# Mixed transformer stack on one core: the last layer's token routing moved inside the mLSTM loop

### What is the reference?

```python
x = x + _L1_attn_ref(_layernorm(x, axis=-1), ...)        # mLSTM, 4 heads
x = x + 0.5 * _L1_ffn_ref(_layernorm(x, axis=-1), ...)   # top 2 of 8 experts

def _L1_ffn_ref(x, w_gate, w_g, w_u, w_d):
    scores = x @ w_gate
    topk_scores, topk_idx = jax.lax.top_k(scores, K)
    topk_probs = jax.nn.softmax(topk_scores, axis=-1)
    gating = jnp.sum(jax.nn.one_hot(topk_idx, E, dtype=topk_probs.dtype) * topk_probs[..., None], axis=-2)
    hidden = jax.nn.silu(jnp.einsum('bsd,edm->ebsm', x, w_g)) * jnp.einsum('bsd,edm->ebsm', x, w_u)
    expert_out = jnp.einsum('ebsm,emd->ebsd', hidden, w_d)
    return jnp.einsum('bse,ebsd->bsd', gating, expert_out)
```

### What does the change do?

Ranking gets a PSUM bank inside the loop: rounds 0 to 2 rank into bank 3, which is that of the fourth head's scores, in steps 16, 24 and 32. ACT copies the bank (128 x 476) to SBUF, paging reads the copy, and PE's next score matmul of head 3 waits for the copy. `choose` now stands in steps 12 to 17, 20 to 25 and 28 to 33, two pieces in most of them; `page` in steps 18 to 20, 26 to 28 and 34 to 36, two pieces in each. POOL sends one tile of round 0 in each of steps 21 to 31 and the last five in step 32; round 1's go in steps 33 to 36, four in each. Rounds 2 and 3 are sent behind the loop, as before. The semaphore `score_kept` is renamed `kept_out` and counts these copies too.

```diff
@@ -477,7 +477,21 @@
 
     def rank_bank(self, r):
 
-        return self.sh.banks[4 if self.run else 7 if r < self.EARLY else 6]
+        if not self.run:
+            return self.sh.banks[7 if r < self.EARLY else 6]
+        return self.sh.banks[3 if r < self.EARLY else 4]
+
+    def ranks(self, r):
+
+        if self.run and r < self.EARLY:
+            return self.later_ranks
+        return self.rank_bank(r)[:, 0:(self.RT + 1) * self.PAIRS]
+
+    def keep_ranks(self, act, r):
+        n = self.ROUNDS * self.run + r
+        act.wait_ge(self.ranked, n + 1)
+        need(act, self.slot_done, n)
+        act.activation(self.later_ranks, self.rank_bank(r)[:, 0:(self.RT + 1) * self.PAIRS], ACT.Copy).then_inc(self.kept_out, 1)
 
     def turns(self, m, ring):
 
@@ -840,9 +852,11 @@
         pg = lambda c: self.pg[:, c, :]
         n0, n1, nb0, nb1 = self.n[:, r, :], self.n[:, r + 1, :], self.nb[:, r, :], self.nb[:, r + 1, :]
         d0, d1 = self.d1[:, r, :], self.d1[:, r + 1, :]
-        rk = self.rank_bank(r)[:, 0:(RT + 1) * G].rearrange("p (t g) -> p t g", g=G)
+        rk = self.ranks(r).rearrange("p (t g) -> p t g", g=G)
         wide = lambda t: t.unsqueeze(1).to_broadcast([P, RT, G])
         dve.wait_ge(self.ranked, n + 1)
+        if self.run and r < self.EARLY:
+            dve.wait_ge(self.kept_out, B + r + 1)
         link(dve.tensor_tensor(n1, n0, rk[:, RT, :], ALU.add))
         link(dve.tensor_scalar(pg(0), n1, float(P) / 2 - 0.5, 1.0 / P, ALU.add, ALU.mult))
         dve.tensor_scalar(pg(2), nb0, float(P), None, ALU.mult)
@@ -2060,7 +2074,11 @@
 
 
     TRI = T + P
-    ROUTED = 12, 22
+    CHOSEN = tuple((f, f, f + 1, f + 1, f + 2, f + 2, f + 3, f + 3, f + 4, f + 4, f + 5) for f in (12, 20, 28))
+    TANH_AT, RANK_AT = (14, 22, 30), (16, 24, 32)
+    PAGED = ((18, 18, 19, 19, 20, 20), (26, 26, 27, 27, 28, 28), (34, 34, 35, 35, 36, 36))
+    SENT = {**{s: (0, s - 21, s - 20) for s in range(21, 32)}, 32: (0, 11, 16), 33: (1, 0, 4), 34: (1, 4, 8), 35: (1, 8, 12),
+            36: (1, 12, 16)}
     ROWS_BEFORE = 8 * B * LAYERS.count("choice")
     SERIES = 8
     THR = 5
@@ -2103,6 +2121,7 @@
         self.n8 = f("n8", [P, 2, 6, TP * NH])
         self.hv, self.d, self.sq, self.hn, self.hg = (f(n, [P, 2, TP, C]) for n in ("hv", "d", "sq", "hn", "hg"))
         self.hT = f("hT", [P, 2, T])
+        self.ranks = f("ranks", [P, (Top2.RT + 1) * Top2.PAIRS])
         mem.at = max(end, mem.at)
         bk = sh.banks
         self.ps, self.pq, self.pvo, self.pav, self.pm = bk[0:4], bk[4], bk[5], bk[6], bk[7]
@@ -2209,6 +2228,8 @@
             need(pe, self.ct_done, NH * b)
             rows = [slice(DH * h, DH * h + DH) for h in range(NH)]
             for h, k in enumerate(rows):
+                if h == NH - 1 and b - 1 in self.RANK_AT:
+                    pe.wait_ge(self.after.kept_out, B + self.RANK_AT.index(b - 1) + 1)
                 pe.matmul(self.ps[h][:, 0:T], self.ks[k, u, 0:P], self.qs[k, u, :], start=True, stop=True)
             for h, k in enumerate(rows):
                 pe.matmul(self.ps[h][:, T:T + P], self.ks[k, u, P:T], self.qs[k, u, P:T], start=True,
@@ -2252,14 +2273,10 @@
             if inside(s):
                 for h in range(NH):
                     attend(s, u, h)
-            if s == B:
-                self.after.rank(pe, 0)
+            if s in self.RANK_AT:
+                self.after.rank(pe, self.RANK_AT.index(s))
             if inside(s - 3):
                 turn_back(s - 3, 1 - u)
-            if s == B + 1:
-                self.after.rank(pe, 1)
-            if s == B + 3:
-                self.after.rank(pe, 2)
 
         pe.wait_ge(sh.consts, sh.N_CONSTS)
         turn_first(0, 0)
@@ -2326,17 +2343,16 @@
                 vo(s + 1, 1 - u)
             if inside(s + 2):
                 decay(s + 2, u)
-            for r, first in enumerate(self.ROUTED):
-                if s == first + 5:
-                    self.after.gate_tanh(act, r)
+            if s in self.TANH_AT:
+                self.after.gate_tanh(act, self.TANH_AT.index(s))
             if inside(s - 3):
                 hT(s - 3, 1 - u)
             if inside(s - 1):
                 square(s - 1, 1 - u)
             if inside(s):
                 avc(s, u)
-            if s == B + 1:
-                self.after.gate_tanh(act, 2)
+            if s in self.RANK_AT:
+                self.after.keep_ranks(act, self.RANK_AT.index(s))
 
         self.norm.scalar(act, 0, 0)
         self.norm.scalar(act, 1, 1)
@@ -2492,20 +2508,14 @@
                 variance(s - 2, u)
             if inside(s - 4):
                 self.moments_next(dve, s - 4, u)
-            if s == self.ROUTED[0] - 1:
+            if s == self.CHOSEN[0][0] - 1:
                 self.after.first_counts(dve)
-            for r, first in enumerate(self.ROUTED):
-                if s == first:
-                    self.choosing = self.after.choose(dve, r)
-                if first <= s < first + self.after.CHUNKED:
-                    next(self.choosing, None)
-            if s == B:
-                self.after.whole(self.after.page(dve, 0))
-            if s == B + 1:
-                self.after.whole(self.after.page(dve, 1))
-                self.after.whole(self.after.choose(dve, 2))
-            if s == B + 3:
-                self.after.whole(self.after.page(dve, 2))
+                self.parts = [[part(dve, r) for part in (self.after.choose, self.after.page)] for r in range(len(self.CHOSEN))]
+            if s >= self.CHOSEN[0][0]:
+                for parts, chosen, paged in zip(self.parts, self.CHOSEN, self.PAGED):
+                    for part, places in zip(parts, (chosen, paged)):
+                        for _ in range(places.count(s)):
+                            next(part, None)
 
         def gate_weights(b):
             if b == 0:
@@ -2565,12 +2575,8 @@
                 scale(s - 2, u)
             if inside(s - 5):
                 self.scale_next(pool, s - 5, 1 - u)
-            if s == B:
-                self.after.send_rows(pool, 0)
-            if s == B + 1:
-                self.after.send_rows(pool, 1, 0, 8)
-            if s == B + 2:
-                self.after.send_rows(pool, 1, 8)
+            if s in self.SENT:
+                self.after.send_rows(pool, *self.SENT[s])
 
         sh.start(pool, self.x0)
         causal(0, 0)
@@ -2684,7 +2690,7 @@
             elif kind == "mlstm":
                 mem.at = above_top2
                 layer = Mlstm(sh, "mlstm", mem)
-                first["top2"].later_scores = layer.score
+                first["top2"].later_scores, first["top2"].later_ranks = layer.score, layer.ranks[:, :]
                 assert first["top2"].big <= layer.dead_end
             first[kind] = layer
             layers.append((layer, n, 0))
```

More of the change, by code:

```diff
@@ L444, in __init__ @@
         s = lambda n: sh.sem(f"{tag}_{n}")
-        self.route, self.gap_done, self.tanh_done, self.score_kept = s("route_steps"), s("gap_done"), s("tanh_done"), s("score_kept")
+        self.route, self.gap_done, self.tanh_done, self.kept_out = s("route_steps"), s("gap_done"), s("tanh_done"), s("kept_out")
         self.chosen, self.ranked = s("chosen"), s("ranked")
@@ L513, in slot_tensor @@
         if s > self.LAST_DOWN and s % 2 and inside(b):
-            pe.wait_ge(self.score_kept, b)
+            pe.wait_ge(self.kept_out, b)
             self.slot_score(pe, s).then_inc(self.scored, 1)
@@ L543, in slot_keep @@
             act.activation(self.kept[:, r % 2, TP * i:TP * i + TP, :], self.psc.rearrange("p (t e) -> p t e", t=TP),
-                           ACT.Copy).then_inc(self.score_kept, 1)
+                           ACT.Copy).then_inc(self.kept_out, 1)
     def slot_scalar(self, act, s):
@@ L549, in slot_scalar @@
             act.wait_ge(self.xT_ready, self.turned + b + 1)
-            need(act, self.score_kept, b - 1)
+            need(act, self.kept_out, b - 1)
             act.activation(self.xT[:, b % 2, :], self.pt[:, 0:T], ACT.Copy).then_inc(self.xT_done, 1)
@@ L773, in choose @@
             sc = self.kept[:, r % 2, :, :]
-            dve.wait_ge(self.score_kept, self.RB * (r + 1))
+            dve.wait_ge(self.kept_out, self.RB * (r + 1))
         else:
@@ L826, in choose @@
         dve.scalar_tensor_tensor(out=col(GATES + 1, r), in0=tk(15), scalar=0.25, in1=tk(12), op0=ALU.mult, op1=ALU.max)
-    CHUNKED = 10
     def whole(self, part):
```

### Where does the old version spend its time?

How to read it: one execution, slowest core, us unless ns; L and a number is a source line. 1 busy time by engine, 2 the same in 40 slices (tenths; PEclk the granted TensorE clock), 3 DMA queues, 4 the chain that set the end, 5 groups by cost and what they waited for, 6 DMA issues and landing times.

```text
span 1671.0 us, 38909 instructions
## 1 busy us (share of the span) xinstructions
PE 1440.5 (86%) x10269; PEld 1331.9 (80%) x10269; DVE 1309.7 (78%) x3982; ACT 1077.6 (64%) x2728; POOL 1060.7 (63%) x1680
## 2 busy tenths in 40 slices
PE   8799999879966999989749999685999992299996
PEld 8699999868855999978639999684888871199995
DVE  7789999779987888998877777544788885577774
ACT  4588888747735888867626767484777740067674
POOL 7528888676652244465668666541788887776665
PEclk9999999989987999999959999856999885599998
DMA  6111100390001100010312221131222201222210
GB/s 202 52 33 33 32 31 27 89 222 1 1 1 52 38 28 33 26 43 21 128 40 85 68 63 52 31 87 67 89 77 77 76 26 41 64 79 64 65 49 9
DMA packets 93273, 96.29 MB, mean 58 GB/s; under 512 B 12072, under 2 KB 75709, under 8 KB 92576
## 3 DMA queue, kind: packets, MB, share of 16 engines
q1 hardware_dynamic: 83168, 76.70, 15.9%
q0 software_dynamic: 9920, 17.35, 3.1%
HBM read 63.75 MB, written 33.78 MB: 58 GB/s over the span
## 4 chain that ended last, share of the span: by engine, by line
PE 71%; DVE 11%; POOL 5%; issue 5%; ACT 5%; DMA 1%; SPq 0%; POOLq 0%; DVEq 0%; ACTq 0%
PE banks L669 6%; PE banks L656 4%; PE banks L647 4%; PE banks L649 3%; PE banks L648 3%; PE banks L1314 3%; PE banks L1327 3%; PE banks L1315 3%; PE banks L1316 3%; PE banks L1328 3%; PE banks L1329 3%; PE banks L1354 3%; POOL rt_rows L969 3%; PE banks L1851 2%; PE banks L1852 2%
## 5 line engine op out<-in xcount | busy, mean ns | idle before, releaser
L1585 DVE TENSOR_TENSOR choice_hlo<-choice_h,choice_hhi 128x512 fp32r<-128x512 f32 x256 | 177.7, 735 | 24.8 <-ACT choice_hhi L1434 24.0
L1426 ACT ACTIVATE choice_h<-banks 128x512 f32<-128x512 f32 x256 | 152.4, 600 | 64.5 <-PE banks L1316 46.5
L933 DVE SCALAR_TENSOR_TENSOR top_h<-top_silu,top_xs,banks 128x176 f32<-128x176 f32 x364 | 128.6, 395 | 55.6 <-ACT top_silu L722 55.5
L969 POOL DMA_INDIRECT rt_rows<-X,top_slot x128 | 130.2, 1017 | 45.8 <-issue 35.9
L722 ACT ACTIVATE top_silu<-banks,top_xs 128x352 f32<-128x352 f32 x182 | 100.9, 554 | 87.4 <-PE banks L649 87.4
L1314 PE MATMUL banks<-choice_xin_hi,ec_w_hi 128*128 128x256 f32 x512 | 149.8, 293 | 4.8 <-ACT choice_xin_lo L1419 3.6
L1327 PE MATMUL banks<-choice_hhi,ec_w_hi 128*128 128x256 f32 x512 | 147.2, 288 | 5.0 <-DVE choice_hlo L1585 4.5
L1434 ACT ACTIVATE choice_hhi<-choice_h 128x512 fp32r<-128x512 f32 x256 | 146.5, 625 | 0.0
L1315 PE MATMUL banks<-choice_xin_lo,ec_w_hi 128*128 128x256 f32 x512 | 145.9, 285 | 0.0
L1316 PE MATMUL banks<-choice_xin_hi,ec_w_lo 128*128 128x256 f32 x512 | 145.7, 284 | 0.0
L1328 PE MATMUL banks<-choice_hlo,ec_w_hi 128*128 128x256 f32 x512 | 144.3, 282 | 0.0
(11 more groups left out here) (348 smaller groups left out, 5332.2 us busy)
## 6 DMA issues: line engine op xcount, KB each, us to landing
choice_token_row<-choice_tokens SPq DMA_DIRECT2D x64, 256.0 KB, 3.1
mlstm_run_row<-mlstm_run SPq DMA_DIRECT2D x32, 512.0 KB, 3.5
rt_rows<-rt_blank SPq DMA_DIRECT2D x2, 6188.0 KB, 37.1
top_xs<-rt_rows SPq DMA_DIRECT2D x182, 68.0 KB
X<-in_x SPq DMA_DIRECT2D x8, 512.0 KB, 6.9
ec_stage<-in_ec_w SPq DMA_DIRECT2D x2, 2048.0 KB, 12.4
X<-rt_y SPq DMA_DIRECT2D x8, 512.0 KB, 7.0
rt_rows<-X,top_slot POOLq DMA_INDIRECT x128, 2.3
```

The costliest lines, as they stand in the source:

```text
L969: pool.indirect_dma_start(d.region[self.run], bass.IndirectOffsetOnAxis(ap=self.slot[:, t:t + 1], axis=0), self.sh.rows[:, t, :], None).th ...
L1585: dve.tensor_tensor(flat(self.hlo), self.h[:, c, :], flat(self.hhi).bitcast(F32), ALU.subtract).then_inc(self.hlo_done, 1)
```

### What were the times without the change?

| what | us |
|---|---|
| median of 3 runs (lowest to highest) | 1675.41 (1675.09 to 1676.08) |
| the profiled execution: its own time / its span | 1672.77 / 1671.0 |
| mLSTM loop, step of sequence s, steady (1206.66 to 1240.81 is 5 steps) | 6.83 |
| last matmul of attention (L2226) | ends near 1369.2 |
| POOL: sends of round 0 | 1383.45 to 1403.8 |
| POOL: sends of round 1, in two halves of 8 | 1407.95 to 1417.9, 1419.35 to 1429.3 |
| POOL: sends of round 2 (16), round 3 starts behind them | 1432.01 to 1452.58 |
| DVE: choose of round 2, L780 to L826, unbroken | 1394.72 to 1401.0 |

### What was predicted before the run?

PE was taken to set the loop's step and POOL's sends the end behind it. The loop grows by about 14 us and the tail gives back 17, a gain of about 3 to 4: 1672 us, range 1663 to 1682.

### What happened to the run time?

Run time stayed within half a per cent, up by 0.43%.

| | before | after |
|---|---|---|
| median, us (lowest to highest, 10 runs each) | 1675.25 (1669.29 to 1678.07) | 1682.26 (1676.21 to 1685.30) |
| ratio of the times, 95% interval | | 1.0043 (1.0027 to 1.0059): slower by 0.43% |
| profiled execution: its own time / its span | 1672.77 / 1671.0 | 1682.48 / 1680.4 |
| loop, step 12 to step 32 | 134.9 | 160.6 |
| step 32 to the first expert block | 81.7 | 64.0 |

A step is dated here by POOL's head-mean instruction (L2545 before, L2555 after), which runs once a step. For step 12 it starts at 1239.50 before and 1241.20 after, for step 32 at 1374.36 and 1401.76; the first expert block starts at 1456.04 and 1465.73. So of the 9.4 us that the span grew, 1.7 had come before step 12, where the program has not changed, the loop grew by 25.7 us, and the tail behind it shrank by 17.7 us.

A forecast was written before the change was run, and what follows sets the result against it.

The forecast's parts named there:

- The tail: Behind the loop: POOL's sends end near 1435, so the first expert block begins near 1439, 17 us earlier.
- Ranks on PE: In the loop: two ranks, each 2.27 us plus 0.4 of matmul, in steps PE fills, cost 5.2 us.
- Sends: In the loop: one more send makes POOL's step 7.7 us, 0.87 over PE's; eleven steps 9.6, less about 1 of slack.
- Paging on DVE: In the loop: 7.7 us of paging over three steps runs about 3.7 over, half hidden, so 2 for round 0.
- some 1.3 us of slack: In the loop: DVE's assumed slack in each of the three steps that take a paging.
- a lag behind PE: In the loop: DVE's lag hides about half of paging's 3.7 us excess, leaving 2 for round 0.
- its sum (5.2 + 2 + 9.6 - 1 - 2, about 14): The loop's growth: ranks, round 0's paging and sends, less POOL's slack and round 1's overlap, about 14 us.
- an overlap with the sends: In the loop: round 1's rank and paging partly overlap with POOL's longer steps, by some 2 us.
- The way to slower that the prediction named: In the loop: DVE, PE and POOL excesses add up, choosing overfills DVE; loop +22 us, time 1680; slower by over 0.2%: 0.23.

### Why was the prediction wrong?

The main cause: paging on DVE inside the mLSTM loop is not hidden, it lengthens the loop by about its full duration. Two pagings of 7.3 us of DVE work each, taken out of the loop with the sends already out of it, made the loop shorter by 14.8 us in the traces, and by 12.2 by the timed medians. That is about half or more of the 25.7 us that the change adds to twenty steps of the loop, against a tail that became 17.7 us shorter. DVE's busy time tells the same: over the twenty steps it was not busy for 16.9 us in the kernel before, 18.9 in the changed one, and between 16.5 and 19.4 in the kernels with the sends moved back, with sends and paging moved back, and with paging one step earlier. Whatever work it was given, the loop grew by nearly that much.

Point by point:

- The tail. It was forecast that the expert blocks would start 17 us sooner behind the loop, because POOL's indirect sends (1.29 us each) set the tail, eleven of them move into the loop and POOL no longer waits there for paging. Measured: 17.7 us. With the sends put back in the tail alone, 13.8 of them were lost again, and with paging put back there too the rest of the gain: 82.1 us against 81.7 before the change.
- Ranks on PE. Forecast 5.2 us for two in the loop; measured 6.0, with the copies and the denser choosing, in the kernel that keeps those in the loop and nothing else. That the sizes are near is in part luck. PE's busy time did not grow by the ranks: it was 133.74 us at a granted clock of 0.87 before, and 132.56 us at 0.93 in that kernel. DVE's grew by 3.7 us (118.0 to 121.7), and PE waited 1.9 us for ACT's copies of the bank, neither of which the forecast counted here. How the 6.0 us divide was not tried.
- Sends. It was said that POOL, at 6.41 us of back-to-back work, would with one send more set steps of 7.7 us and cost 8.6 us. Measured: 4.9 us. So the term was too large, and its mechanism, POOL setting the step, shows in two steps only: steps 23 and 25 took 6.68 and 6.53 us without sends and 7.84 and 7.56 with them. Steps 21, 22 and 24 took over 8 us even without. With the sends out of the loop POOL waited for DVE for 32.5 us of the twenty steps, and with them for 21.6 (10.4 before the change): 10.9 of their 14.0 us fell into time that POOL would have waited. DVE, with the same work, was busy 5.4 us longer with the sends in the loop, because some of its operations took longer; that is as much as the sends cost. That those longer operations are the whole cost is an inference from these sums.
- Paging on DVE, the step that failed. The forecast gave DVE "some 1.3 us of slack" in each step and hid half of the excess in a lag behind PE, which made 2 us for the first round. For the second round's paging its sum (5.2 + 2 + 9.6 - 1 - 2, about 14) has no term at all, only 2 us off for an overlap with the sends. The runs showed 14.8 us for two. The one row that it had for DVE is a step before any routing, 5.34 busy of 6.83, which leaves 1.49. In the steps that matter DVE had 118.0 busy of 134.9. Of the other 16.9 us it waited 8.3 for PE (5.9 for the scores, 0.3 a step, and 2.4 once for an output) and 0.8 for POOL, and the remaining 7.8 are short gaps, most of them behind its own results. The change brings 23.7 us of DVE work into those steps, and the waits for the scores are no shorter for it, 6.8 us. So even the mean of 0.3 was not used. The likely reason is the fixed order of DVE's work on a sequence: a step that is too long makes PE wait for the weights, and a short one later does not give it back. With the same paging moved one step earlier the old places gave back 6.0 us and the new ones took 6.1, which fits.
- Where the pieces stand matters little. Half of a paging (six operations on 128 x 448, 4.0 us) meets two choosing pieces in steps 20 and 28. With the pieces spread more evenly the loop was 3.5 us shorter by one trace each and 1.3 by the medians, which is not clear of the spread, and the rest of the cost stayed.

The sum as measured: 6.0 + 14.8 + 4.9 = 25.7 us on the loop, less 17.7 in the tail. The three terms add up because they are steps of one series, first the sends taken out and then paging; in another order they could divide otherwise. By the medians they are 7.2, 12.2 and 4.4, together 23.8. The way to slower that the prediction named, excesses that add up instead of overlapping, is near to what happened, at 25.7 us where it had 22; but it looked for the extra in the choosing, and most of it lay in the paging.

A long wait of PE is followed by slow matmuls. After the wait of 3.46 us in step 20 the attention matmuls took 0.61 us a pair where they took 0.39 before it, and PE stayed slow for about 10 us. Whether this adds to the 14.8 us was not tried apart, but little is left for it: DVE's busy time alone accounts for 14.5, and DVE waited for PE no longer with the two pagings in the loop (7.9 us) than without them (9.6).

### What carries over to other kernels?

Read the slack of an engine from its waits in the very steps that get the work, not from its busy share in a quiet step: short gaps behind its own results are not slack. Before you move a piece of work into a pipelined loop, look for a wait of its size at its place; here there was none on DVE, and about the whole duration went onto the loop, while on POOL, which did wait, most of the sends were hidden. Price each part of a bundled move by itself: here eleven sends gave 13.8 us in the tail for 4.9 in the loop, while the paging that they need cost the loop 14.8 and gave 4.

### What did the runs show of the hardware?

After a long wait PE's granted clock can stay near its lower level (1.2 of 2.4 GHz) for some time. Around the wait of 3.46 us that ends at 1307.21, windows view of the kernel after:

```profile
1297.30:1307.20 9.90, 6.40 (x56) 5.46 (x55) 9.23 (x26) 5.75 (x18) 7.95 (x13) 0.96 0.14 53
1307.20:1317.40 10.20, 10.19 (x52) 9.24 (x53) 8.11 (x29) 4.04 (x12) 5.71 (x11) 0.53 0.16 54
1317.40:1327.30 9.90, 9.75 (x87) 8.92 (x90) 9.27 (x31) 8.38 (x27) 7.55 (x13) 1.00 0.21 67
```

The clock is 0.53 in the 10.2 us behind the wait, where PE is busy without a break, and 1.00 in the next. The Trainium skill, page "TensorE: Matmul & The Clock Gate", section "Part 1: The HAM clock gate", says that the slow clock is the default and that activity lifts it; the return to 1.00 behind the wait agrees. But PE also loses clock without having waited. Two steps of the kernel before, windows view:

```profile
1240.81:1247.64 6.83, 6.83 (x50) 6.29 (x54) 5.60 (x21) 4.29 (x15) 6.27 (x11) 0.84 0.22 82
1254.47:1261.30 6.83, 6.83 (x57) 6.21 (x57) 6.40 (x23) 5.40 (x17) 6.12 (x12) 0.91 0.21 79
```

PE is busy for 6.83 of 6.83 us in both and is granted 0.84 and 0.91. Over steps 12 to 32 the kernel before, with PE idle for 1.1 us, was granted 0.87, and the kernel with paging and sends out of the loop, with PE idle for 8.3 us, 0.93. So a PE that never stands still does not have the full clock for that in this loop.

DVE's small operations take longer beside POOL's masks. In the kernel after, DVE's same 8-element operation took 0.60 us at 1290.13, beside a POOL mask (L2544) that ran from 1289.85 to 1291.3, and 0.17 at 1297.67, before the next mask began, timeline:

```profile
1290.13 0.60 DVE L2467 SCALAR_TENSOR_TENSOR mlstm_n<-mlstm_av 128x8 f32<-128x8 f32 x1
...
1297.67 0.17 DVE L2467 SCALAR_TENSOR_TENSOR mlstm_n<-mlstm_av 128x8 f32<-128x8 f32 x1
```

The Trainium skill, page "SBUF — State Buffer", section "SBUF: two separate sides", says that the two engines share a port pair, which is locked for a whole instruction when DVE reads two operands from SBUF and POOL's instruction reads SBUF too, and the other engine waits. These rows fit it: the operation has two inputs. What it comes to in the loop can be read in part from the kernel with its sends put back in the tail: with the sends in the loop DVE's nearly equal number of instructions took 5.4 us more, and this operation's twenty took 6.4 us instead of 5.0.
